# Layer 2 of a recurrent kernel: the experts' block 0 taken to its end ahead of block 1, and 21 scatters of rows sent in the stage before instead of 17

## The diff under test

Five tiles (0, 2, 3, 5, 6) send both their scatters first, so that block 0's buffers may be overwritten: 21 scatters go in the attention's stage and 11 behind it. Block 0 is taken through both halves up, the turn of its activations and the multiplication down, and its result is stored, all ahead of block 1; block 2 becomes the first step of the interlaced order, and the loops start one pass later. ScalarE waits for the first 21 scatters ahead of block 0 and for the other 11 ahead of block 1's rows.

```diff
@@ -37,6 +37,7 @@
 NBLK = 2 * NB * SEQ // P + E - 1
 PT_RING = 8
 EARLY_ROWS = NT - 2
+OVER_BLOCK0 = (0, 2, 3, 5, 6)
 XN_BUFS, GATE_BUFS = 4, 3
 
 
@@ -150,6 +151,10 @@
         s.x1_stored, s.converted, s.kept_in = (s.sem(n) for n in ("x1_stored", "converted", "kept_in"))
         s.xn_ready = s.sem("rows_normal")
         s.first_sorted, s.sorted = s.sem("first_rows_sorted"), s.sem("other_rows_sorted")
+        s.by_place = ([(t, k) for t in OVER_BLOCK0 for k in range(2)] +
+                      [(t, 0) for t in range(NT) if t not in OVER_BLOCK0] +
+                      [(t, 1) for t in range(NT) if t not in OVER_BLOCK0])
+        s.first_rows = NT + len(OVER_BLOCK0)
         s.raw0_in = [s.sem(f"raw0_in{i}") for i in range(3)]
         s.messages_stored = [s.sem(f"messages_stored{i}") for i in range(4)]
 
@@ -1194,8 +1199,8 @@
     TURN_BANKS = (0, 1, 4, 5)
     LOW_IN_ROUND = {0: 2, 1: 3, 2: 4, 3: 5, 5: 6}
 
-    BY_PLACE = [(0, 0), (0, 1)] + [(t, 0) for t in range(1, NT)]
-    FIRST = len(BY_PLACE)
+    BY_PLACE = s.by_place
+    FIRST = s.first_rows
 
     (dv, turned, turned_out, g1_in, zeroed, logit, logit_out, lt, p_ex, p_exd,
      chosen_ready, counted, slots_ready, mask_ready, consts2_in) = (sem(n) for n in (
@@ -1260,7 +1265,7 @@
             pool.wait_ge(slots_ready, 2)
 
 
-            for i, (t, k) in enumerate(BY_PLACE):
+            for i, (t, k) in enumerate(BY_PLACE[:FIRST]):
                 send_rows(s, t, k, s.first_sorted)
                 if i % 4 == 3:
                     pool.wait_ge(s.first_sorted, 16 * (i + 1))
@@ -1614,6 +1619,10 @@
     spread, mixed = sem("weights_spread"), sem("mixed")
     high_in = [sem(f"high_in{i}") for i in range(2)]
     NCH = len(CHUNKS)
+    REST = 16 * (len(s.by_place) - s.first_rows)
+    block0_in_x = {t for at, n in ((0, D), (2 * D, FF + 2 * FR), (2 * D + 2 * (FF + 2 * FR), D))
+                   for t in range(at // D, (at + n - 1) // D + 1)}
+    assert block0_in_x <= set(OVER_BLOCK0)
 
 
     with nc.Block() as block:
@@ -1642,9 +1651,9 @@
                 bring_chunk(pool, s, e, c, W[:, at0:at0 + n]).then_inc(high_in[j % 2], 16)
 
 
-            for t in range(1, NT):
-                send_rows(s, t, 1, s.sorted)
-            pool.wait_ge(s.sorted, 16 * (NT - 1))
+            for t, k in s.by_place[s.first_rows:]:
+                send_rows(s, t, k, s.sorted)
+            pool.wait_ge(s.sorted, REST)
             bring_raw(0)
 
             for stored in s.messages_stored:
@@ -1710,7 +1719,7 @@
 
             sp.sem_inc(y_in0, 16)
             sp.sem_inc(y_in1, 16)
-            sp.wait_ge(s.sorted, 16 * (NT - 1))
+            sp.wait_ge(s.sorted, REST)
             load(1, 1)
             sp.wait_ge(x_turned, 1)
             load(2, 0)
@@ -1768,20 +1777,25 @@
                 act.wait_ge(y_out, b)
                 act.dma_start(ys[ds((b - 1) * P, P), :], y[:, 1 - par]).then_inc(y_in[1 - par], 16)
 
-            def step(b, par, first=False, last=False, early=False):
+            def step(b, par, last=False, early=False):
                 silu(b, par, 0)
                 if not last:
                     rows(b + 1, 1 - par)
-                if not first:
-                    turned(b)
+                turned(b)
                 silu(b, par, 1)
-                if not first:
-                    result(b, par, early)
+                result(b, par, early)
 
             rows(0, 0)
-            act.wait_ge(s.sorted, 16 * (NT - 1))
-            step(0, 0, first=True)
-            step(1, 1, early=True)
+            act.wait_ge(s.first_sorted, 16 * s.first_rows)
+            silu(0, 0, 0)
+            silu(0, 0, 1)
+            turned(1)
+            result(1, 1, True)
+            act.wait_ge(s.sorted, REST)
+            rows(1, 1)
+            silu(1, 1, 0)
+            rows(2, 0)
+            silu(1, 1, 1)
             step(2, 0, early=True)
             with act.Fori(1, (NBLK - 3) // 2) as i:
                 step(i * 2 + 1, 1)
@@ -1851,9 +1865,14 @@
 
             rows(0, 0)
             multiply(0, 0, 0)
+            multiply(0, 0, 1)
+            turned(1)
             rows(1, 1)
-            multiply(0, 0, 1)
-            with dve.Fori(0, (NBLK - 3) // 2) as i:
+            multiply(1, 1, 0)
+            rows(2, 0)
+            multiply(1, 1, 1)
+            step(2, 0)
+            with dve.Fori(1, (NBLK - 3) // 2) as i:
                 step(i * 2 + 1, 1)
                 step(i * 2 + 2, 0)
             step(NBLK - 2, 1)
@@ -1943,8 +1962,14 @@
             turn_rows(0, 0)
             off = weights(0)
             up(0, 0, off, 0)
+            up(0, 0, off, 1)
+            turn_act(0, 0)
+            down(0, off)
             turn_rows(1, 1)
-            up(0, 0, off, 1)
+            off = weights(1)
+            up(1, 1, off, 0)
+            turn_rows(2, 0)
+            up(1, 1, off, 1)
 
             def step(b, par, last=False):
                 off = weights(b)
@@ -1956,7 +1981,8 @@
                 before = place(b - 1)
                 down(b - 1, before)
 
-            with pe.Fori(0, (NBLK - 3) // 2) as i:
+            step(2, 0)
+            with pe.Fori(1, (NBLK - 3) // 2) as i:
                 step(i * 2 + 1, 1)
                 step(i * 2 + 2, 0)
             step(NBLK - 2, 1)
```

## What the kernel has to compute

```python
xn = _layernorm(x, axis=-1)
s = _L1_attn_ref(xn)                      # attention across the batch, 256 rows by 8
g = _silu(_L1_ffn_ref(xn, ...))           # the experts
x = x + s * g

# _L1_ffn_ref: xt 2048 x 512, E = 8, K = 2, F = 800
probs = softmax(xt @ gate_w.T)
top_vals, top_idx = top_k(probs, K)
top_vals = top_vals / sum(top_vals)
h1 = einsum('th,efh->tef', xt, w1)
h3 = einsum('th,efh->tef', xt, w3)
act = silu(h1) * h3
expert_out = einsum('tef,ehf->teh', act, w2)
y = einsum('te,teh->th', w_full, expert_out)   # w_full: top_vals at top_idx, else 0
```

## Baseline

| what | value |
|---|---|
| median time of three runs | 1452.44 us |
| span of the profiled execution | 1451.4 us |
| TensorE matmul (PE) busy | 1354.5 us, 93% |
| VectorE, ScalarE, GpSimd busy | 48%, 38%, 43% |
| PE's share of the chain that ended last | 38%, of which the up matmuls (L1903) 23%, the down matmuls (L1926) 11% |
| GpSimd's waits for scatters between groups of four, in the attention's stage | 13.2 us in 4 waits, the longest 5.6 us |
| scatters (L1149) | 32, from 787.6 to 859.6 us |

### Its profile

The page is one execution under the profiler, slowest core; times in us unless marked ns, Lnnn a source line. Parts: engine busy times, 40 slices in busy tenths (PEclk is TensorE's granted clock), DMA queues, the critical chain, the costliest instruction groups (busy, mean ns, idle before and its releaser), DMA issues. The chain is left out here.

```text
span 1451.4 us, 25144 instructions
## 1 busy us (share of the span) xinstructions
PE 1354.5 (93%) x7894; PEld 1148.2 (79%) x7895; DVE 692.4 (48%) x1634; ACT 557.4 (38%) x1766; POOL 617.4 (43%) x527
## 2 busy tenths in 40 slices
PE   6989899999999999999976849999999999999996
PEld 6934477878888878787755849999999999999992
DVE  6362376767676767676746712222222222322227
ACT  3431276565666565666535301121211121211214
POOL 0020155444444445454525348071735353572443
PEclk9999999999999999999989979999999999999999
DMA  9035790000000000000006478182846464682548
GB/s 297 3 87 143 265 386 33 15 15 14 15 14 14 14 14 14 14 14 15 15 20 238 153 255 266 42 286 65 299 164 209 149 201 158 193 283 71 148 159 311
DMA packets 73661, 184.17 MB, mean 127 GB/s; under 512 B 6640, under 2 KB 15232, under 8 KB 73296
## 3 DMA queue, kind: packets, MB, share of 16 engines
q0 software_dynamic: 25056, 96.99, 19.9%
q1 hardware_dynamic: 42944, 76.38, 15.9%
q10 hardware_dynamic: 5616, 10.23, 2.0%
HBM read 127.74 MB, written 55.84 MB: 126 GB/s over the span
## 5 line engine op out<-in xcount | busy, mean ns | idle before, releaser
L1903 PE MATMUL bank<-expert_weights,rows_t 128*128 x1872 | 361.9, 349 | 2.1 <-DVE rows_t L1818 2.1
L1903 PEld LDWEIGHTS bank<-expert_weights,rows_t 128*128 128x128 f32 x1872 | 343.3, 190 | 6.0 <-issue 2.7
L1000 ACT ACTIVATE room<-bank,room 128x256 f32<-128x256 f32 (+1 forms) x512 | 209.3, 416 | 115.4 <-DVE room L913 115.4
L1028 POOL TENSOR_TENSOR room<-room 128x1024 f32<-128x1024 f32 (+1 forms) x128 | 188.1, 1470 | 119.4 <-DVE room L890 119.4
L1830 DVE TENSOR_TENSOR x_keep<-x_keep,bank 128x400 f32<-128x400 f32 x78 | 44.5, 571 | 314.6 <-ACT x_keep L1755 313.3
L764 PE MATMUL bank<-room 96*128 (+2 forms) x1024 | 188.9, 327 | 0.0
L1144 POOL TENSOR_TENSOR expert_weights<-x_keep,expert_weights 128x1600 fp32r<-128x1600 f32 (+2 forms) x49 | 160.2, 3270 | 47.1 <-DMA expert_weights<-w 46.5
L764 PEld LDWEIGHTS bank<-room 96*128 96x128 f32 x1024 | 159.0, 191 | 13.7
L1926 PE MATMUL bank<-expert_weights,act_t 128*128 x702 | 165.6, 389 | 1.0 <-ACT act_t L1760 1.0
L1039 POOL TENSOR_TENSOR room<-room 128x256 f32<-128x256 f32 x128 | 93.3, 729 | 170.8 <-DVE room L974 169.5
L1755 ACT ACTIVATE x_keep<-bank 128x400 f32<-128x400 f32 x78 | 39.4, 505 | 300.0 <-PE bank L1903 291.3
(11 more groups left out here) (260 smaller groups left out, 1817.0 us busy)
## 6 DMA issues: line engine op xcount, KB each, us to landing
expert_weights<-w POOLq DMA_DIRECT2D x31, 800.0 KB, 6.9
x_keep<-w POOLq DMA_DIRECT2D x28, 800.0 KB, 5.3
x_keep<-w POOLq DMA_DIRECT2D x14, 768.0 KB, 5.1
expert_weights<-w POOLq DMA_DIRECT2D x14, 768.0 KB, 6.7
rows_by_expert<-room SPq DMA_DIRECT2D x1, 9984.0 KB, 30.0
results_by_row<-room SPq DMA_DIRECT2D x1, 9984.0 KB, 55.4
x_keep<-rows_by_expert SPq DMA_DIRECT2D x39, 256.0 KB
results_by_row<-x_keep ACTq DMA_DIRECT2D x39, 256.0 KB, 3.1
```

Source lines behind the costliest of these rows:

```text
L1000: last = sc.activation(Pr[:, m % 4, hh, 0:w], scores_bank(m)[:, w * hh:w * hh + w], ACT.Exp, bias=nb[:, par, hh:hh + 1], accum_out=sm[:, p ...
L1028: g.tensor_tensor(pr, pr, rs[:, one[1] % 2].unsqueeze(2).broadcast_to([P, 4, w]), ALU.mult).then_inc(normed, 1)
L1903: last = mm(psum(2 * hf + w)[:, 0:HF], xgT[:, par, of_x, P * k:P * k + P], W[:, ds(off + (of_w * SLOT + (k * 2 + w) * FF + hf * HF), HF)], ...
```

## Measured

Change in run time: -0.6%.

The changed kernel took 1442.07 us (median of four runs, 1440.37 to 1442.40) against 1451.75 us for the kernel before in the same comparison: a ratio of 0.994, 95% interval 0.9928 to 0.9952. That is 9.7 us less. The profiled execution spans 1439.9 us.

The account below looks back on a forecast made before the run. TensorE was taken as held by scatters at the experts' start, then busy at full clock, so gains there reach the end. Filling and shortening the idle time sums to about 8.5 us: 1444.0 us, between 1441.0 and 1448.0.

Parts of the forecast that it names:

- The sum of 8.5 us: Start of the experts' stage: earlier scatters and block 0 finished before block 1 gain about 8.5 us, 0.6%.
- The four scatters in the attention's stage fit: Attention's stage: the four scatters moved ahead fit on GpSimd, which had idled 17.10 us.
- The strongest way to the slower side: Attention's stage: scatters add wholly and clock falls, 13 us lost against 8.5 gained, about 1457 us; slower had chance 0.04.
- When the rows arrive: Behind the barrier: last of 11 scatters sent about 5.1 us earlier, landing near 857.2; block 1's rows there near 860.
- The clock: TensorE at the start of the experts' stage: 19 matmuls down about 4.4 us, block 0's second half 852.3 to 856.9.
- bad case: Clock falls in the new short gaps: the 2.3 us lost before stay lost, and 6 are left.
- The multiplication down: Block 0, after its activations are transposed: 19 matmuls, about 4.4 us, ending at 865.
- The short waits: TensorE around block 0's end: idle some 1.5 us before transposing, 1 after, some 3 at turning block 1's rows.

## Looking back

### Why the prediction was right in its sum, and where its terms were off

**The main cause.** TensorE's idle time at the start of the experts' stage is filled with the rest of block 0. In the stretch from the first turn of rows in that stage to the turn of block 1's activations it stood idle 14.9 and 15.6 us in two profiles of before, and 6.5 and 6.6 us in two with the change, for the same matmuls; the stretch went from 49.3 to 41.7 us (means of two profiles each), and behind it TensorE is busy without a gap for some 500 us, so the gain is kept. The new order of the blocks alone, with the scatters left where they were, took 1442.08 us, as long as the whole change (1442.07). The four scatters moved alone, with the blocks in the old order, took 1443.96 us: they shorten the same idle time, from 14.9 to 9.9 us, but do not fill it.

**The size.** 1444.0 us was forecast and 1442.07 measured. The sum of 8.5 us was meant for the start of the experts' stage (its own end points, block 2 begun at 878 instead of 886.95, give 8.95), and there 7.6 us were found (49.3 to 41.7), a little less. The measured 9.7 us hold some 2 us more, which no step of the prediction foresaw. The 95% interval of the measured ratio stands for 7.0 to 10.5 us and so includes 7.6; one more run of each kernel gave 7.0 us (1450.22 to 1443.22). About 1 us of the rest is seen at the end of layer 1, ahead of the place of the change, without a cause that was shown. So that the two times lie within 2 us of each other says little by itself: the median of the kernel before alone was 1451.75 us in one comparison and 1450.48 us in the next.

**The four scatters in the attention's stage fit.** That step held: GpSimd had 17.10 us of idle time at the barrier before and 8.57 with the change, and the stage took 81.0 to 81.3 us with 17 or 21 scatters, apart from one execution of the kernel before at 83.5 us. The strongest way to the slower side asked for two things, the scatters coming on top of that stage and a clock that falls; only the second happened.

**When the rows arrive.** Also held: the last scatter was sent 12.7 us behind the first of the stage (838.29 to 851.01), 5.2 us less than before (17.9), and the rows of block 1 were asked for as soon as it had landed, 2.7 us later (853.74). The Trainium skill, "DMA: Bandwidth & Descriptors", section "Anatomy of one DMA — SWDGE (gpsimd) path", fits a transfer issued by GpSimd with about 2.0 us and the bytes at 436 GB/s; an estimate by that page is 2.6 us for the 256 KB of a scatter (128 rows of 2 KB). The changed kernel's trace is near it, with 2.7 us for the last scatter and a median of 3.0 us for all 32. What the prediction did not say, though its own times had the rows there near 860 and TensorE ready for them at 865, is that hastening the rows was worth nothing beside the new order of the blocks: with that order and all 15 scatters left behind the barrier, the rows were asked for at 859.47 and turned at 862.88 without a wait.

**The clock was the mis-sized term.** The sum took the clock as full behind block 0 and kept its fall for a bad case, in which 2.3 us are lost and 6 are left. The clock did fall. The multiplication down was put at 4.4 us and took 6.06; the first half of block 1 took 6.18 us, against 4.54 at the later pace. The windows of these two stretches in the changed kernel show why (start and end, length, then busy time and instructions of PE, PEld, DVE, ACT and POOL; the last three numbers are the granted clock, the DMA share and GB/s):

```profile
856.13:862.19 6.06, 6.06 (x19) 4.81 (x20) 1.07 (x3) 0.00 (x0) 0.62 (x2) 0.72 1.05 411
865.19:871.37 6.18, 6.18 (x26) 6.09 (x27) 0.00 (x0) 0.00 (x0) 5.57 (x6) 0.72 0.91 328
```

Both were granted 0.72 of full speed, behind idle times of 1.46 and 0.91 us, and of 2.40 us. The same 24 matmuls of block 1 in the kernel with the new order of the blocks alone:

```profile
865.88:870.50 4.62, 4.62 (x26) 4.58 (x27) 0.00 (x0) 0.00 (x0) 3.31 (x1) 1.00 1.04 399
```

At 1.00 they need 4.62 us. So the clock took about 1.7 us in the multiplication down and 1.6 us in block 1, some 3.3 us in all, more than the 2.3 us of the bad case. That more than 6 us were left all the same has to do with block 0 and one of the waits (below), and with the 0.45 us by which the sum is short of its own end points.

The share of 0.72 is a mean over two levels, half and full. Cut finer, the same two stretches of the changed kernel, and what follows them, show these:

```profile
857.00:859.00 2.00, 2.00 (x6) 1.60 (x5) 0.23 (x1) 0.00 (x0) 0.00 (x0) 0.50 1.03 398
860.00:862.19 2.19, 2.19 (x11) 1.71 (x10) 0.00 (x0) 0.00 (x0) 0.51 (x1) 1.00 1.03 415
865.19:866.50 1.31, 1.31 (x7) 1.31 (x8) 0.00 (x0) 0.00 (x0) 1.01 (x3) 1.00 0.82 311
867.00:869.50 2.50, 2.50 (x10) 2.47 (x9) 0.00 (x0) 0.00 (x0) 2.50 (x1) 0.50 0.85 312
870.50:880.82 10.32, 10.32 (x62) 10.24 (x61) 2.01 (x4) 1.78 (x4) 8.99 (x6) 1.00 0.90 297
```

The multiplication down ran at half clock up to some point between 859 and 860 us. Block 1 began at full clock and fell to half only when its matmuls had been running for over 1.3 us. The Trainium skill, "TensorE: Matmul & The Clock Gate", section "What's actually happening", states that the clock is either at 1.2 or at 2.4 GHz. These windows agree, with 0.50 and 1.00.

**The short waits were nearly right.** 1.5 us was forecast ahead of the turn of activations, 1.46 was measured; 1 us behind it, 0.91; some 3 us ahead of block 1, 2.40 us behind the turn of its rows. Counted from the first turn of rows, block 1's first half began at 26.09 us (865.19 less 839.10), where 26.05 was forecast (868.4 less 842.35): block 0's two halves had gone 0.8 us faster than forecast (11.00 against some 11.8), and that and a wait 0.6 us shorter ahead of block 1 made up for the slower multiplication down. From there on the lower clock in the first half of block 1 had nothing to set against it, and that left 7.6 us of the forecast 8.5 in the profiles.

### What to carry to other kernels

Where an engine waits for data behind a barrier, look for work whose inputs are already there and put it into the gap, rather than only hasten the data: here the second half of block 0 and its multiplication down covered all that the earlier scatters would have bought, and the two remedies did not add up. Take the gain from a stretch in which all kernels do the same work, measured as its idle and its busy time apart; two profiled executions of the same kernel before differed by 3.0 us in span (1451.4 and 1448.4), two of the changed one by 1.5 us (1439.9 and 1441.4). When a long gap is broken into short ones, count the clock behind each of them.

### What the runs showed of the hardware that was not expected

Idle times of 0.9 to 2.4 us between bursts of matmuls went with a granted clock of 0.72 in the changed kernel, and its second profile repeated it (the first half of block 1 took 6.18 and 6.17 us). In the one profile of the kernel with the new order of the blocks and the scatters left where they were, the same waits stood ahead of the same matmuls (1.45, 0.91 and 2.40 us), and block 1 ran at 1.00. Why, was not shown: the scatters end later there, but with one profile chance is not ruled out. That clock is why its stretch is 1.4 us shorter than the changed kernel's: from block 1 on it takes 14.08 us against 15.63.

At the end of layer 1, ahead of every scatter, the last 24 matmuls of that stage took 5.82 to 5.83 us at a granted clock of 1.00 in the three profiles of kernels with 21 early scatters, and 7.47 to 7.70 us at 0.73 to 0.76 in the three of kernels with 17. Layer 2 begins about 1.1 us earlier in the former (757.13 to 757.79 against 758.04 to 758.88). So the clock is where this time goes, but three profiles of each kind do not tell chance from an effect of the change, and why the clock differs stays open.
